# State-space attention and experts: four row buffers, and a new order for the side work

## The chip, the cores and the metric

The kernel runs on the 8 cores of one Trainium2 chip. Each core makes 512 rows of the output, and the cores don't talk to each other. The metric is the device time of the slowest core in microseconds (us). Engines: PE (TensorE), DVE (VectorE), ACT (ScalarE), POOL (GpSimd), SP (SyncE, which issues most DMAs).

## What is computed

The input is x, 2 sequences of 2,048 tokens by 256 channels. Each row is normalised over its channels, and then:

```python
xc = silu(causal_conv4(x_norm) + conv_b)              # depthwise, 4 taps
delta = softplus(xc @ Wd.T + bd)
Bm, Cm = xc @ Wb.T, xc @ Wc.T                         # 16 states each
h = exp(A * delta) * h + delta * xc * Bm              # per channel and state, over time
y = sum over the 16 states of h * Cm
x1 = x + ((y * sigmoid(x_norm @ Wg.T + bg)) @ Wo.T + bo)
out = x1 + top2_experts(norm(x1)) + shared_expert(norm(x1))
```

The experts are 8, with 352 hidden values and a squared ReLU; two of them are chosen for each token by a sigmoid score, and a shared one runs for all.

## The kernel before

Each core owns the last 512 tokens of what it reads, and reads up to 1,536 tokens ahead of them only for the state h at the border. The tokens are cut into four chunks of 512 (c = 0 to 3; chunk 3 is the core's own). The past is given in reverse order, so the state at the border is a plain sum: over the tokens t of exp(-a * R[t]) * u[t] * B[t], with R the running sum of delta and u = delta * xc. So no scan is needed there, but one product and one reduction for each state and channel. Channels lie on the partitions, in two halves h = 0, 1 of 128.

The heavy work is a row of 64 units, in this order on every engine:

- 16 near units (q = 0 to 15), one for each state n: chunk 0, both halves, 1,024 columns.
- 32 far units (q = 16 to 47), two for each state, one per half: chunks 1 and 2, 1,024 columns.
- 16 own units (q = 48 to 63): chunk 3. Here VectorE scans over the tokens, and the result is weighed by C and summed over the states on PE.

A unit has two operands. ScalarE makes the decay exp(-a * R) (`decay`, L883 and L887). The input u * B comes from one of three makers, by the tables `PE_INPUT` and `DVE_INPUT`: PE multiplies uT (u with tokens on the partitions) by a diagonal matrix of B, which spreads B over the channels on the way (`make_input`, L1475, or as a transpose at L1336 where ScalarE has scaled uT by B itself, `SCALED`); GpSimd (L683, L686) or VectorE (L1136, L1139) multiplies u by a row of B that a DMA has spread over all 128 partitions. VectorE then multiplies and sums both (`reduce`, L1147 near, L1150 far) or scans (`scan`, L1165). Diagonals are made by ScalarE (`DIAG_ACT`, L863, scaled ones L861) or by GpSimd (L645), into three buffers.

What has to be free before a unit: one operand lies in PSUM in one of three slots of two banks (banks 4 to 5, 6 to 7, 2 to 3; `slot_of`, q modulo 3), the other in a ring of five SBUF buffers (`ring`). Both are given free by the reduction that used them. The spread rows lie in `ROWS` = 2 buffers of 512 KB over all partitions (`Bb`), used in turn; a buffer is given free by the product that reads its row, and SP waits for that in `load_row` (L580) before it sends the next one (L585). Since SP issues in order, everything behind that row waits too.

The side work, which prepares the chunks, is put between the units by `STEPS`: a table that says for each engine ahead of which unit which step is done. Steps are `stats`, `std`, `shift`, `norm` (normalise), `turn` (transpose into `xpT` or `xoT`), `conv`, `silu`, `z` (projection for delta), `soft` (softplus), `delta`, `R`, `u`, `br` (projection to B and C rows, stored to DRAM by SP's `store`), `bt` (their transpose `BT`), `ut` (transpose of u), `gate`, `sigm`. PE's results of side steps go to banks 0 and 1 for the most part (`place`), and a step waits until the one before it in that bank is read. `silu` needs another function table on ScalarE than everything else: each change is an ACT_TABLE_LOAD.

In the own part GpSimd weighs the states of `POOL_C` (0 to 12) with rows of C (L694), VectorE the rest (L1179). PE transposes the former into sums with tokens on the partitions (L1509) and adds the latter as they are (L1514); in between ScalarE copies the token sums (L918) and PE turns them back (L1523). The 16 rows of C are loaded by SP in the order of `STEPS["sp"]` into 8 buffers; row n waits for the weighing of n - 8. The last two states are done in two halves of 256 tokens, so that gating, projection, second norm and experts of the first half begin early.

`JOB_FILL` and `INPUT_FILL` put matmuls on zeros ahead of a step (L1529), which compute nothing and keep PE busy while it waits.

## Time and profile before

| | us |
|---|---|
| median of 3 runs | 218.99 (218.87 to 220.16) |
| own time of the profiled execution | 221.37 |
| its span on core 1, the slowest | 219.6 |
| spans of the eight cores | 214.6 to 219.6 |
| busy on core 1: PE, DVE, ACT, POOL | 191.9, 177.0, 165.6, 108.2 |

The span runs from the first to the last instruction of a core; the time of an execution also holds what lies around it. The rows further down are of this one execution. A row of a timeline merges neighbours of one kind: start, duration, engine, line, operation, output from input, count, and in brackets how long the engine had been idle and what released it. Busy times of a stretch count time in which the engine ran at least one instruction.

### The profile page before, as it was taken

The numbers are of one execution on the slowest core, as the hardware profiler recorded it, in microseconds if no ns is written. First come the engines' busy times: TensorE is split into PE (matmuls) and PEld (weight loads), VectorE is DVE, ScalarE is ACT, GpSimd is POOL, SyncE is SP. The second block draws the span as 40 slices with busy tenths as digits, with TensorE's granted clock in tenths as the row PEclk, the third lists the DMA queues.
The fourth block names the chain that finished last, engine by engine and source line by source line (L and its number), as shares of the span: only waits on it lengthen the run. The fifth ranks groups of instructions, "written<-read, shape, count | busy, mean of one in ns | idle before, by whom it ended". The sixth has DMA issues, their size and how long they took to land.

```text
span 219.6 us, 3571 instructions; the slowest of 8 cores (214.6 to 219.6 us)
## 1 busy us (share of the span) xinstructions
PE 191.9 (87%) x1164; PEld 138.7 (63%) x1164; DVE 177.0 (81%) x353; ACT 165.6 (75%) x282; POOL 108.2 (49%) x71
## 2 busy tenths in 40 slices
PE   8989787968997996869989997999968869999993
PEld 2443344525854942366689877999956648866672
DVE  2895588999989985959889789999989655378883
ACT  2568899788976988769998499999994044398860
POOL 1121219275942098099999977999990000000000
PEclk9999999979999999999999999999999999999999
DMA  4928151999697522634333880586200000000003
GB/s 140 270 81 142 31 124 38 127 164 160 93 246 114 157 34 95 128 68 95 97 110 51 118 309 3 104 107 126 54 0 0 0 3 0 0 0 3 1 0 96
DMA packets 9442, 19.17 MB, mean 87 GB/s; under 512 B 1232, under 2 KB 3792, under 8 KB 9424
## 3 DMA queue, kind: packets, MB, share of 16 engines
q1 hardware_dynamic: 7552, 15.25, 31.0%
q0 software_dynamic: 1152, 3.15, 9.2%
q10 hardware_dynamic: 720, 0.55, 0.9%
q8 instruction: 9, 0.15, 0.3%
q14 instruction: 9, 0.07, 0.1%
HBM read 21.31 MB, written 0.79 MB: 101 GB/s over the span
## 4 chain that ended last, share of the span: by engine, by line
PE 53%; DVE 14%; issue 11%; DMA 8%; ACT 6%; POOL 5%; DVEq 0%; ACTq 0%; POOLq 0%; SPq 0%
PE banks L1475 18%; PE banks L1396 5%; PE banks L1618 5%; DMA Bb<-bc_far 4%; PE banks L1631 4%; PE banks L1509 4%; DVE ring L1150 3%; PE banks L1336 3%; PE banks L1608 3%; PE banks L1406 3%; PE banks L1601 2%; PE banks L1514 2%; POOL ring L683 2%; DMA xin<-x 2%; DVE xin L1165 2%
## 5 line engine op out<-in xcount | busy, mean ns | idle before, releaser
L1475 PE MATMUL banks<-diag,uT 128*128 128x128 f32 x512 | 62.0, 278 | 5.1 <-DVE ring L1150 4.4
L1475 PEld LDWEIGHTS banks<-diag,uT 128*128 128x128 f32 x512 | 59.7, 193 | 10.6 <-DVE ring L1150 7.8
L1150 DVE SCALAR_TENSOR_TENSOR ring<-banks,ring 128x1024 f32<-128x1024 f32 x32 | 38.0, 1221 | 9.4 <-POOL ring L683 6.4
L683 POOL TENSOR_TENSOR ring<-u,Bb 128x1024 f32<-128x1024 f32 x14 | 32.9, 2377 | 15.1 <-DMA Bb<-bc_far 9.3
L1165 DVE TENSOR_TENSOR_SCAN xin<-ring,h_first,banks 128x512 f32<-128x512 f32 (+1 forms) x20 | 23.1, 1206 | 0.9 <-ACT ring L887 0.6
L883 ACT ACTIVATE banks<-R,negA 128x1024 f32<-128x1024 f32 x16 | 17.7, 1115 | 5.6 <-DVE ring L1150 4.5
L1147 DVE SCALAR_TENSOR_TENSOR ring<-banks,ring 128x512 f32<-128x512 f32 x32 | 20.5, 682 | 1.0 <-POOL ring L686 0.6
L887 ACT ACTIVATE ring<-delta_own,negA 128x512 f32<-128x512 f32 x28 | 18.4, 708 | 0.0
L883 ACT ACTIVATE ring<-R,negA 128x1024 f32<-128x1024 f32 x16 | 17.3, 1137 | 0.0
L1396 PE MATMUL banks<-xc,wf 128*128 128x512 f32 x32 | 17.1, 661 | 0.0
L659 POOL TENSOR_TENSOR u<-delta,xc 128x512 f32<-128x512 f32 x6 | 7.6, 1269 | 18.3 <-DVE delta L1022 18.3
L645 POOL TENSOR_SCALAR_AFFINE_SELECT diag<-BT 128x1024 f32<-128x1024 f32 (+1 forms) x13 | 12.4, 961 | 7.6 <-ACT BT L793 7.5
L694 POOL TENSOR_TENSOR xn<-xin,xc 128x1024 f32<-128x1024 f32 x6 | 14.2, 2373 | 3.4 <-DVE xin L1165 3.1
L1314 DVE SCALAR_TENSOR_TENSOR u<-banks,share,u 128x256 f32<-128x256 f32 x30 | 13.0, 476 | 3.6 <-PE banks L1631 2.1
L863 ACT ACTIVATE diag<-ident,BT 128x128 f32<-128x128 f32 x48 | 15.1, 387 | 0.0
L940 ACT ACTIVATE xc<-banks 128x1024 bf16<-128x1024 f32 (+1 forms) x16 | 12.1, 807 | 2.1 <-PE banks L1618 2.1
L887 ACT ACTIVATE banks<-R,negA 128x512 f32<-128x512 f32 x18 | 11.6, 678 | 1.9 <-DVE ring L1147 1.2
L1529 PE MATMUL banks<-still 128*128 128x512 bf16 x42 | 12.0, 449 | 1.1 <-DVE still L959 1.1
L1385 PE MATMUL banks<-xpT,gate 128*128 128x512 f32 x24 | 10.9, 598 | 1.7 <-DVE xpT L1047 1.2
L1618 PE MATMUL banks<-xc,wuT 128*128 128x512 bf16 (+1 forms) x54 | 11.8, 355 | 0.0
L1631 PE MATMUL banks<-wdT,uT 128*128 128x256 bf16 x96 | 11.8, 273 | 0.0
L686 POOL TENSOR_TENSOR ring<-u,Bb 128x1024 f32<-128x1024 f32 x5 | 11.8, 2363 | 0.0
(167 smaller groups left out, 364.6 us busy)
## 6 DMA issues: line engine op xcount, KB each, us to landing
Bb<-bc_far SPq DMA_DIRECT2D x8, 512.0 KB, 5.0
xc<-bc_own SPq DMA_DIRECT2D x12, 256.0 KB, 6.6
wuT<-w_up POOLq DMA_DIRECT2D x4, 384.0 KB, 9.4
wdT<-w_down POOLq DMA_DIRECT2D x4, 384.0 KB, 10.9
Bb<-bc_near SPq DMA_DIRECT2D x3, 512.0 KB, 7.8
xin<-x SPq DMA_DIRECT2D x2, 512.0 KB, 9.3
more_c<-bc_own SPq DMA_DIRECT2D x4, 256.0 KB, 6.4
xpT<-w_tail SPq DMA_DIRECT2D x1, 776.0 KB, 7.8
```

The lines of the kernel that those rows point to most:

```text
L683: g.tensor_tensor(sum_in_sbuf(q), u[:, h, a:b], row, ALU.mult).then_inc(input_pool, 1)
L694: g.tensor_tensor(weighed(n), state(n), c_row(n).unsqueeze(1).broadcast_to([P, DH, CH]), ALU.mult).then_inc(weighted_p, 1)
L863: last = s.activation(diag[:, d % DIAGS, k * P:(k + 1) * P], ident[:], ACT.Copy, scale=BT[:, a // P + k, n:n + 1])
L883: last = s.activation(dst, R[:, h, a:b], ACT.Exp, scale=negA[:, h, n:n + 1])
L887: last = s.activation(both(dst)[:, i], src, ACT.Exp, scale=negA[:, i, n:n + 1])
L1147: last = v.scalar_tensor_tensor(out=both(drop)[:, i], in0=both(keep)[:, i], scalar=1.0, in1=both(drop)[:, i], op0=ALU.mult, op1=ALU.mult, ...
L1150: last = v.scalar_tensor_tensor(out=drop, in0=keep, scalar=1.0, in1=drop, op0=ALU.mult, op1=ALU.mult, accum_out=acc[:, 1, h, n:n + 1])
L1165: last = v.tensor_tensor_scan(state(n)[:, h, part], both(dec)[:, h, part], both(inp)[:, h, part], first, ALU.mult, ALU.add)
L1396: last = t.matmul(result("z", c, o), WdT[:, h, o * P:(o + 1) * P], xc[:, c, h], start=False, stop=(h == DH - 1))
L1475: last = t.matmul(sum_in_psum(q)[:, col:col + P], uT[:, a // P + k, i * P:(i + 1) * P], diag[:, d % DIAGS, k * P:(k + 1) * P], start=True, ...
L1618: last = t.matmul(up_bank(j)[:, part], wuT[:, e, h, j * P:(j + 1) * P], xb[:, h, part], start=(h == 0), stop=(h == DH - 1))
L1631: last = t.matmul(down_tile(e, k), hq[:, e % 2, j, k * P:(k + 1) * P], wdT[:, e, j, :], start=(j == 0 and k == told[0]), stop=False, skip_ ...
```

## The change

Tables and allocation rules change; the arithmetic stays. In order of the program:

- Rows: `ROWS` is 4. Buffers 0 and 1 are `Bb` as before, 2 and 3 are `xin[:, 1]` and `xin[:, 2]`, the x of chunks 1 and 2, free once these are normalised. A row takes the buffer that was used least recently (`row_buffer`). The own row may use only the two in `Bb`, as the states of the own part are written into `xin`.
- Makers: near 11 goes from VectorE to GpSimd; near 6 goes from PE to GpSimd, near 7 the other way. GpSimd makes the u of all chunks, as it did before, at other places.
- Diagonals: ScalarE makes near 7, far 0 and own 2, 3, 6 and 8 to 14 (10 of its own in the own part, 13 before); GpSimd makes near 4 and own 4, 5, 7 and 15 now, and own 2 no more. `SCALED` takes effect for own 2, 11, 13 and 14 (before 11 to 15). `DIAG_AHEAD` is 1 instead of 2.
- Weighing: GpSimd weighs state 13 too, so 14 states; `POOL_LAG` is 3, so its products stand three units later among its own diagonals.
- Side work: `STEPS` is re-sorted on all engines. The normalisations of chunks 0, 1 and 3, `br` 0, `ut` 2 and `turn` 3 go from VectorE to ScalarE; `turn` 0 and `bt` 2 go the other way. `silu` 2,0 and `silu` 2,1 of ScalarE have a decay between them now. `R_Z`, the list of running sums that take delta's lower bound from PSUM, is (0,1) and (1,0) for (0,0) and (0,1).
- PSUM: `BANK` names the bank of 14 side steps one by one, and slots of units are given least recently used first (`slot_at`), the third one from unit 2 on and until own 12.
- Fills: 38 on side steps instead of 7 (among them 7 ahead of `turn` 2, 13 ahead of `turn` 3), and 6 ahead of inputs of PE (3 at q = 16, 3 at q = 51; those named for 6 and 48 are not made by PE).
- SP sends the second part of the tail weights behind six far rows instead of ahead of the first, and the C rows in another order.

The helpers of `EARLY`, `PE_ROWS` and `NEAR_SBUF` come in too, with empty tables: nothing of them is issued.

```diff
-ROWS = 2
+ROWS = 4
-DVE_INPUT = {'near': (0, 5, 11, 15), 'far': (3,), 'own': ()}
+DVE_INPUT = {'near': (0, 5, 15), 'far': (3,), 'own': ()}
-DIAG_ACT = {'near': (4, 6), 'far': (0,), 'own': (3, 4, 5, 6, 7, 8, 9, 10, 11, 12, 13, 14, 15)}
+DIAG_ACT = {'near': (7,), 'far': (0,), 'own': (2, 3, 6, 8, 9, 10, 11, 12, 13, 14)}
-DIAG_AHEAD = 2
-SUM_LAG, WEIGH_LAG, POOL_LAG = 3, 1, 1
+DIAG_AHEAD = 1
+SUM_LAG, WEIGH_LAG, POOL_LAG = 3, 1, 3
-JOB_FILL = {('conv', 1, 1): 7}
-INPUT_FILL = {}
+JOB_FILL = {('turn', 2, 0): 7, ('z', 2, 0): 2, ('turn', 3, 0): 13, ('conv', 2, 1): 2, ('z', 1, 1): 5, ('gate', 3, 1): 5, ('conv', 0, 1): 2, ('bt', 3, 0): 2}
+INPUT_FILL = {6: 2, 48: 16, 51: 3, 16: 3}
-R_Z = ((0, 0), (0, 1))
+R_Z = ((0, 1), (1, 0))
...
     "sp": {
-        15: [("c", 0), ("c", 1), ("c", 2), ("c", 3), ("c", 4), ("c", 5), ("c", 6), ("c", 7), ("c", 8), ("c", 9), ("c", 10),
-            ("c", 11), ("c", 12), ("c", 13), ("c", 14), ("c", 15)],
+        14: [("store", 3), ("c", 2), ("c", 6), ("c", 0), ("c", 5)],
+        15: [("c", 7), ("c", 4), ("c", 3), ("c", 1), ("c", 12), ("c", 9), ("c", 8), ("c", 11), ("c", 13), ("c", 14),
+            ("c", 10), ("c", 15)],
...
+        slot_at = []
+        for q in range(len(units)):
+            free = range(3 if WIDE_FROM <= q < FIRST_OWN + LAST_WIDE else 2)
+            slot_at.append(min(free, key=lambda i: max([p for p, j in enumerate(slot_at) if j == i], default=i - 3)))
...
+        row_buffer = []
+        for part, n, count in loads:
+            free = range(2 if part == "own" else ROWS)
+            row_buffer.append(min(free, key=lambda i: max([g for g, j in enumerate(row_buffer) if j == i], default=i - ROWS)))
+
+        def rows_in(i):
+
+            return Bb[:, i] if i < 2 else xin[:, i - 1].rearrange("p k d -> p (k d)")
...
-                if g >= ROWS:
-                    before, first, rows_before = loads[g - ROWS]
+                if loads_before(g) and (early or parts_of(g) == 1):
+                    before, first, rows_before = loads[loads_before(g)[-1]]
...
+                if row_buffer[g] >= 2 and not loads_before(g) and (early or parts_of(g) == 1):
+                    for j in range(2):
+                        sp.wait_ge(normed[row_buffer[g] - 1][j], len(tiles_in(row_buffer[g] - 1, j)[0]))
```

How the instructions stand, first on ScalarE in the near part. L767 and L764 are silu of the two halves of a chunk, L774 and L776 softplus, L863 a group of diagonals, L887 a decay. Before, from the decay of near 5 to softplus of chunk 1:

```order
L887 ACTIVATE banks<-R,negA 128x512 x2
L767 ACT_TABLE_LOAD
L767 ACTIVATE xc<-u_own 128x512
L764 ACTIVATE xc<-banks,small_s 128x512
L731 ACT_TABLE_LOAD
L887 ACTIVATE ring<-R,negA 128x512 x2
L774 ACTIVATE spl<-banks 128x512
L776 ACTIVATE spl<-spl 128x512
```

The changed kernel, from ahead of the decay of near 5 to that of near 6 (L862 and L859 are silu, L869 and L871 softplus, L960 diagonals, L983 a decay):

```order
L862 ACT_TABLE_LOAD
L862 ACTIVATE xc<-u_own 128x512
L826 ACT_TABLE_LOAD
L983 ACTIVATE banks<-R,negA 128x512 x2
L859 ACT_TABLE_LOAD
L859 ACTIVATE xc<-banks,small_s 128x512
L960 ACTIVATE diag<-ident,BT 128x128 x4
L826 ACT_TABLE_LOAD
L983 ACTIVATE banks<-R,negA 128x512 x2
```

Two loads of the table have become four.

Second, the rows on SP from the first store of B and C to the last far row. `bc_near` and `bc_far` are the rows in DRAM, `Bb` and `xin` the buffers. Before:

```order
L570 DMA bc_near<-bcT 32x512
L585 DMA Bb<-bc_near 128x1024
L585 DMA Bb<-bc_near 128x512 x2
L585 DMA Bb<-bc_near 128x1024 x2
L585 DMA Bb<-bc_near 128x512
L570 DMA bc_far<-bcT 32x512
L609 DMA eb_r<-rows 128x8
L611 DMA xpT<-w_tail 128x512
L611 DMA xpT<-w_tail 128x1552
L570 DMA bc_far<-bcT 32x512
L585 DMA Bb<-bc_far 128x1024 x8
```

The changed kernel:

```order
L664 DMA Bb<-bc_near 128x1024
L664 DMA Bb<-bc_near 128x512
L690 DMA eb_r<-rows 128x8
L692 DMA xpT<-w_tail 128x512
L636 DMA bc_far<-bcT 32x512 x2
L664 DMA xin<-bc_far 128x1024 x2
L664 DMA Bb<-bc_far 128x1024 x2
L664 DMA xin<-bc_far 128x1024 x2
L692 DMA xpT<-w_tail 128x1552
L664 DMA Bb<-bc_far 128x1024 x2
```

The far rows go to `xin` and `Bb` in pairs, and the large weight load stands between the sixth and the seventh.

Third, GpSimd at the beginning of the own part. L686 (L779 in the changed kernel) is an own input, L645 (L728) a group of diagonals, L694 (L787) a weighing. Before:

```order
L645 AFFINE_SELECT diag<-BT 128x512
L686 TENSOR_TENSOR ring<-u_own,Bb 128x1024 x2
L694 TENSOR_TENSOR xn<-xin,xc 128x1024 x2
L694 TENSOR_TENSOR pb_more<-xin,xc 128x1024
L694 TENSOR_TENSOR xn<-spl,xc 128x1024
```

The changed kernel:

```order
L779 TENSOR_TENSOR ring<-u_own,Bb 128x1024 x2
L728 AFFINE_SELECT diag<-BT 128x512
L787 TENSOR_TENSOR xn<-xin,xc 128x1024
L728 AFFINE_SELECT diag<-BT 128x512
L787 TENSOR_TENSOR xn<-xin,xc 128x1024
L787 TENSOR_TENSOR pb_more<-xin,xc 128x1024
L728 AFFINE_SELECT diag<-BT 128x512
L787 TENSOR_TENSOR xn<-spl,xc 128x1024
```

Two groups of diagonals now stand between the weighings of the first four states, and a third further down.

## Rows read from the trace of the kernel before

**Rows 1.** The cores: span and mean granted TensorE clock.
```profile
core 1: 219.6 us, clock 0.992
core 3: 214.6 us, clock 0.992
```

**Rows 2.** Busy time by stretch on core 1, instructions in brackets.
```profile
core 1: us, PE busy (x) PEld busy (x) DVE busy (x) ACT busy (x) POOL busy (x), PEclk, DMA share, GB/s
25.05:74.50 49.45, 41.79 (x214) 26.21 (x213) 44.41 (x97) 42.26 (x75) 24.18 (x20) 0.97 0.70 128
74.50:130.64 56.14, 49.66 (x312) 36.67 (x312) 45.14 (x76) 46.85 (x50) 47.72 (x26) 1.00 0.49 116
130.64:172.47 41.83, 37.78 (x312) 35.48 (x311) 39.53 (x38) 36.44 (x84) 30.60 (x13) 1.00 0.31 53
172.47:219.60 47.13, 41.05 (x254) 30.89 (x254) 31.12 (x86) 25.14 (x46) 0.00 (x0) 1.00 0.04 12
73.76:128.49 54.73, 48.25 (x309) 36.38 (x308) 43.80 (x75) 45.44 (x49) 45.90 (x26) 1.00 0.47 107
133.24:164.26 31.02, 29.01 (x256) 28.21 (x256) 30.48 (x26) 31.02 (x73) 30.59 (x13) 1.00 0.42 69
```

**Rows 3.** Timeline of GpSimd on core 1.
```profile
76.79 9.33 POOL L683 TENSOR_TENSOR ring<-u,Bb 128x1024 f32<-128x1024 f32 x4 [9.25 <-DMA Bb<-bc_far]
...
92.96 4.69 POOL L683 TENSOR_TENSOR ring<-u,Bb 128x1024 f32<-128x1024 f32 x2 [5.80 <-DVE ring L1150]
...
125.00 0.66 POOL L645 TENSOR_SCALAR_AFFINE_SELECT diag<-BT 128x512 f32<-128x512 f32 x1
...
161.89 2.37 POOL L694 TENSOR_TENSOR xn<-xin,xc 128x1024 f32<-128x1024 f32 x1
```

**Rows 4.** DMAs on core 1: all far rows, and landing of the C rows.
```profile
Bb<-bc_far SPq DMA_DIRECT2D x8, 512.0 KB, 5.0
...
DMA to landing us min/median/max: 4.2/6.6/9.7
```

**Rows 5.** Timeline of GpSimd on core 3.
```profile
87.81 4.69 POOL L683 TENSOR_TENSOR ring<-u,Bb 128x1024 f32<-128x1024 f32 x2 [2.04 <-DMA Bb<-bc_far]
...
128.64 2.35 POOL L694 TENSOR_TENSOR xn<-xin,xc 128x1024 f32<-128x1024 f32 x1 [3.46 <-DVE xin L1165]
```

**Rows 6.** Timeline of VectorE on core 1.
```profile
23.76 1.26 DVE L1035 TENSOR_TENSOR_SCAN R<-delta,R,banks 128x512 f32<-128x512 f32 x1
...
46.50 2.90 DVE L1038 TENSOR_TENSOR_SCAN R<-one,R,delta 128x512 f32<-128x512 f32 x1
...
68.54 1.28 DVE L1038 TENSOR_TENSOR_SCAN R<-one,R,delta 128x512 f32<-128x512 f32 x1
...
77.39 1.22 DVE L1150 SCALAR_TENSOR_TENSOR ring<-banks,ring 128x1024 f32<-128x1024 f32 x1
```

**Rows 7.** Timeline of ScalarE on core 1.
```profile
34.55 1.26 ACT L863 ACTIVATE diag<-ident,BT 128x128 f32<-128x128 f32 x4
...
43.53 1.28 ACT L767 ACT_TABLE_LOAD   x1
44.83 0.63 ACT L767 ACTIVATE xc<-u_own 128x512 f32<-128x512 f32 x1
...
52.09 1.08 ACT L749 ACTIVATE xn<-xin,shift,rstd 128x256 f32<-128x256 f32 x2
...
55.60 1.01 ACT L797 COPY uT<-banks 128x1024 f32<-128x1024 f32 x1
...
73.18 1.29 ACT L887 ACTIVATE banks<-R,negA 128x512 f32<-128x512 f32 x2
...
166.49 1.07 ACT L918 COPY R<-banks 128x512 f32<-128x512 f32 x2 [0.49 <-PE banks L1509]
```

**Rows 8.** Timeline of PE on core 1.
```profile
128.63 1.90 PE L1529 MATMUL banks<-still 128*128 128x512 bf16 x8
...
170.47 1.03 PE L1514 MATMUL banks<-pb_more,ident 128*128 128x256 f32 x4
```

**Rows 9.** Timeline of VectorE on core 3.
```profile
123.40 1.22 DVE L1150 SCALAR_TENSOR_TENSOR ring<-banks,ring 128x1024 f32<-128x1024 f32 x1 [0.65 <-ACT ring L883]
```

255 lines of the change are left out of this document (173 added, 82 removed).

## The prediction

> **What bounds the kernel now.** I read the cores first: the slowest, core 1, needs 5.0 us longer than core 3 on the same program at the same granted clock [rows 1]. Then the busy time by leg of core 1 [rows 2]. The cuts are ScalarE's first decay (25.05), the end of its decay for state 15 of the near part (74.5), the first scan of the own part (130.64), and the first gating of the sum over states (172.47), behind which come the projection and the experts (47.13 us). I call the legs start, near, far, own and tail. In no leg does one engine carry the time alone: near has VectorE at 44.4 of 49.45 us and ScalarE at 42.3, far has PE 49.7, GpSimd 47.7, ScalarE 46.9 and VectorE 45.1 of 56.1, own has VectorE 39.5 of 41.8. So a lighter VectorE helps only until the next engine is reached, and I looked at the waits in each leg.
>
> In far, VectorE stands for GpSimd's products, and GpSimd for rows: 9.25 us for the first far row, 5.80 us more before 92.96 [rows 3]. The profile puts the second wait down to VectorE; but that multiply needs row 4, which can only be sent when row 2's buffer is read out at 86.1, and a far row takes 5.0 us from issue to landing [rows 4], so I take it for the row. Core 3 shows what that is worth: VectorE begins far at the same time there, but GpSimd waits 2.04 us in place of 5.80 and weighs its first state at 128.64, where core 1 does so at 133.24, where the stretch of its products begins [rows 2, 5]. Those 4.6 us are nearly the whole difference of the two spans. Two row buffers make the kernel pay for the speed of its DMAs.
>
> **The change, leg by leg** (on the profiled execution: span 219.6, own time 221.4 us, that is 2.4 us over the median of 218.99; I take the change in us from the span and put it on the median).
>
> Start. The batch statistics of chunk 3 and both deltas of chunk 0 now stand ahead of the running sums R of chunk 0 on VectorE, and ScalarE copies `br` 0. Before, the second R ran from 23.76 for 1.26 us [rows 6]; now two R scans follow the second delta at about 23.2, so the first decay comes at 25.7 at best. The first of them is of the form with `one`, which took 2.90 us where GpSimd was multiplying and 1.28 us where GpSimd was idle [rows 6], and GpSimd makes `u` 0 at that time: 27.3 at worst. I take 26.5, that is +1.5 us.
> The Trainium skill (SBUF — State Buffer, "Who interferes with whom") says that a VectorE operation with two SBUF inputs and a GpSimd operation that reads SBUF shut each other out for a whole instruction; the trace agrees with 2.90 against 1.28 us. By it the move to the PSUM form helps chunk 1 by what it costs chunk 0.
>
> Near. VectorE sheds one multiply (near 11) and two copies (`uT` 2, `xoT`), at about 1.2 us each, which is what 1,024 columns take in the far reduction at 77.39, one normalisation of two tiles, and the stretch of the scan of R (1,0), 2.90 − 1.26 = 1.6 [rows 6]: some 6 us. It can't keep them, as ScalarE is 2 us behind it and is given most of that work. To ScalarE's 42.26 us come two more table loads at 1.28 each (silu of chunk 2 now stands on both sides of a decay), the copy of `uT` 2 (1.01) and two tiles of normalisation (1.08); off go one group of diagonals (1.26) and one small copy of `BT`, which I put at 0.3 [rows 2, 7]. That is 45.4 us from 26.5 on. ScalarE was idle for 49.45 − 42.26 = 7.2 us of the leg. Its waits are for PE and VectorE, which will be ahead of it more often; I walked its steps in order against the PE steps that feed them and find 3.1 us left (before silu of chunk 1, before softplus of chunk 2, and small ones). So near ends at 26.5 + 45.4 + 3.1 = 75.0; bounds 71.9 (no idle) to 79.1 (all of it). VectorE then has one near reduction and is at the first far one at 76.5, where it was at 77.39 [rows 6]: only 0.9 us of its 6 are left.
> A page by itself: the Trainium skill (ScalarE: Activation LUTs, "What ACT_TABLE_LOAD costs") gives 2.66 us for a switch of tables, a drain included; here a load of 1.28 us at 43.53 has the silu start at 44.83 behind it [rows 7], so I go by 1.28.
>
> Far. Rows 1 to 4 go to four buffers and are sent without a wait for products, so GpSimd's 5.80 us go, and its first wait shrinks as `br` 2 comes some 2 us earlier. What is late next is PE: from 73.76 to 128.49 it was busy for 48.25 of 54.73 us [rows 2] with 16 far inputs and the side work of chunk 3. The order of that side work changes, its amount does not. There are 3 fills ahead of the first far input and 7 behind it (5 at the second gate, 2 at `bt` 3); a fill took 0.24 us at the end of far (8 in 1.90) [rows 8], so 1.7 us. The first far input starts at about 74.7, as ScalarE's eight diagonals for it are made last. Of 6.5 us of idle I keep 1.2 at the PSUM slots. That gives 74.7 + 48.25 + 1.7 + 1.2 = 125.8 for the last input, less 0.9, as each stretch ahead of a wait counts some 0.2 us of PE emptying as busy and most waits are gone, and 1.6 for the last reduction and the first state: 126.5, against 130.64. GpSimd needs its 47.7 us from 74.6 on, 122.3, plus 1.2 for two DMA issues: it is hidden, by 3 us. The eight PSUM places that move and `gate` 0 ahead of far 3 lie inside this sum and I give them nothing; if a place is not free, 1 us each is what a ScalarE step costs [rows 7].
>
> Own. VectorE's weighing of state 13 goes (1.2 us), ScalarE makes 10 groups of diagonals for 13. VectorE scans a state in 2.35 us and is now no longer the last: GpSimd has 14 products. Before, 13 took from 133.24 to 164.26, 31.02 us, with under 0.5 us of rest [rows 2], 2.36 to 2.37 each [rows 3]. Now: first one 2.6 behind the first scan, 14 × 2.36 = 33.0, three groups of diagonals of its own inside the chain at 0.6 [rows 3], together 37.4; and 0.6 for the new order of the C rows: C 12 is issued ahead of C 9 and C 8 and waits for state 4's product, so C 8 is third in a queue where a C row took 4.2 us at best and 6.6 at the median [rows 4], some 1.3 us behind the one before each; it would be there 7.7 us after state 4's product, and GpSimd asks for it after three products, 7.1 us. Then PE sums state 13 (0.9), ScalarE copies the tokens (two copies in 1.07, so 0.5 to the first), PE turns them back (1.0) and adds the two halved states (0.9 each) [rows 7, 8]: 42.2 against 41.83 [rows 2]. I take 42.2, +0.4. Both ends: −0.7 if C 8 is there in time and the diagonals fall into gaps, +3.4 if it takes the longest landing of a C row, 9.7 us [rows 4], behind an issue 0.8 us after state 4.
>
> Sum: 126.5 + 42.2 + 47.1 = 215.8 for a span of 219.6, −3.8 us. On the median: 218.99 − 3.8 = 215.2 us.
>
> **Rivals.**
> 1. ScalarE keeps up in near. For it: its idle time is waiting, and everything it waits for moves earlier. Then near ends 3.1 us sooner and far with it: 212.1.
> 2. The near leg eats the gain. ScalarE's 7.2 us of idle stay, since its waits are answers to its own last step (softplus to delta to projection), so near ends at 79.1, 4.1 later; far still gains by the rows: 219.3, no change.
> 3. Slower: ScalarE becomes the bound of near and far both. It begins 1.5 us later, carries 3.1 us more in near and 1.0 (`xoT`) in far, and keeps all its idle, 7.2 and 9.3 us. Near ends at 79.1, far 56.14 + 1.0 later at 136.2 where it was 130.64, +5.6, and own +0.4: 225.0. It decides from the point where near ends beyond 75 and VectorE in far waits for decays rather than products. Against it: on core 3, where rows come fast, VectorE's longest wait in far for a decay was 0.65 us [rows 9].
> 4. The page's 2.66 us for a switch: two more switches at 1.38 above the row, by a drain that this trace does not show, so near is 2.8 later: 218.0.
> That four buffers do nothing, as DMAs are too slow for any number, I leave out: a row of 5.0 us feeds two products of 2.35 us and what GpSimd does between them.
>
> **How the numbers follow.** Forecast 0.48; rival 1 0.20; rival 2 0.18; rival 3 0.12; rival 4 0.02. A measurement of this kernel tells about 1% from no change, 216.8 to 221.2. Faster: 0.44 of the forecast, all of rival 1, 0.04 of rival 2, 0.68. Same: 0.04, 0.12 and 0.02, 0.18. Slower: 0.02 of rival 2 and rival 3, 0.14. The range goes from 210.5 (rival 1, with C 8 in time, 1.1 less, and half of far's 1.2 us of idle gone) to 219.3 (rival 2), which leaves out most of rival 3 and a little below. The forecast's own range is 213.0 to 216.8.
>
> **What would show it.** In the profile after: first decay near 26.5; ScalarE with 45 us in near, and near's last decay at 75; no wait of GpSimd over 1 us for a row behind its first far one, and the legs of cores 1 and 3 alike to 2 us; PE with under 2 us of idle in far and the first own scan at 126.5; in own GpSimd's products back to back and the last one ending after VectorE's scan of state 13. I am wrong if near ends at 79 with ScalarE idle in it (rival 2), if VectorE waits for decays all through far (rival 3), or if GpSimd stands for C 8 by several us.

## The result and the profile after

The changed kernel takes 228.3 us (median of 4 runs, 227.4 to 229.2), beside 219.6 us of the kernel before in the same comparison: ratio 1.041, 95% interval 1.032 to 1.049. It is slower; forecast were 215.2 us in a range of 210.5 to 219.3. (Medians are of all runs and ratios of the undisturbed ones; single disturbed runs occur here and in e1, e5, e9, e14 and e18, and two of four in e4 and e16, for which the two good times are given and no ratio.) The profiled execution took 229.2 us; its cores:

```profile
...
core 1: 219.7 us, clock 1.000
core 2: 227.2 us, clock 0.977
core 3: 227.4 us, clock 0.977
```

(Core 0 and cores 4 to 7: 222.3, 225.1, 221.0, 223.1 and 227.0.) The best core is at 219.7 us where the best of before had 214.6 [rows 1], and the spread is 7.7 us instead of 5.0. So two losses are to be explained: some 5 us on every core, and some 3 us more on the slowest. The legs with the same cuts as before, first core 1, then core 3 (answering to the first four of [rows 2]):

```profile
core 1: us, PE busy (x) PEld busy (x) DVE busy (x) ACT busy (x) POOL busy (x), PEclk, DMA share, GB/s
27.19:78.20 51.01, 44.23 (x231) 26.84 (x230) 40.94 (x94) 45.07 (x75) 28.66 (x20) 1.00 0.61 100
78.20:131.22 53.02, 50.91 (x325) 38.15 (x324) 45.42 (x75) 49.17 (x56) 49.73 (x27) 1.00 0.56 147
131.22:173.01 41.79, 38.73 (x325) 36.16 (x323) 38.39 (x36) 31.69 (x68) 35.57 (x19) 1.00 0.16 52
```
```profile
26.94:80.10 53.16, 47.18 (x231) 28.54 (x229) 40.94 (x94) 45.18 (x75) 28.68 (x20) 0.94 0.57 104
80.10:136.84 56.74, 52.77 (x325) 39.66 (x324) 47.91 (x75) 49.17 (x56) 47.65 (x27) 0.97 0.55 129
136.84:180.34 43.50, 38.78 (x325) 36.11 (x323) 38.68 (x37) 31.67 (x68) 36.82 (x19) 1.00 0.19 50
180.34:227.40 47.06, 41.06 (x254) 30.89 (x254) 31.13 (x86) 25.14 (x46) 0.00 (x0) 1.00 0.04 12
```

ScalarE's work in near is 45.1 us, as forecast (45.4). Its idle time is not: 5.9 us on core 1 and 8.0 on core 3, where 3.1 were forecast. Where that idle lies (timeline of ScalarE, then of VectorE, core 3, near):

```profile
40.77 0.60 ACT L869 ACTIVATE spl<-banks 128x512 f32<-128x512 f32 x1 [1.36 <-PE banks L1507]
...
46.60 1.28 ACT L859 ACT_TABLE_LOAD   x1
49.22 0.69 ACT L859 ACTIVATE xc<-banks,small_s 128x512 f32<-128x512 f32 x1 [1.34 <-PE banks L1496]
...
74.70 1.01 ACT L894 COPY uT<-banks 128x1024 f32<-128x1024 f32 x1 [2.18 <-PE banks L1447]
75.61 1.09 ACT L844 ACTIVATE xn<-xin,shift,rstd 128x256 f32<-128x256 f32 x2
76.61 2.43 ACT L960 ACTIVATE diag<-ident,BT 128x128 f32<-128x128 f32 x8
78.94 1.29 ACT L983 ACTIVATE banks<-R,negA 128x512 f32<-128x512 f32 x2
```
```profile
80.26 0.69 DVE L1258 SCALAR_TENSOR_TENSOR ring<-banks,ring 128x512 f32<-128x512 f32 x1 [3.22 <-ACT banks L983]
```

ScalarE stands 2.18 us for the turned `u` of chunk 2, and a normalisation and eight diagonals are queued behind that copy; VectorE, full to the end of near before, idles 3.22 us for the decay of state 15. The 2.18 and 3.22 us appear on core 1 as 2.17 and 3.21, at full clock, so they belong to the order. Behind the copy TensorE is late too (timeline of PE, core 1, end of near):

```profile
71.68 1.09 PE L1447 MATMUL banks<-ident,u 128*128 128x128 f32 x8 [0.38 <-DVE BT L1156]
73.96 2.99 PE L1650 MATMUL banks<-still 128*128 128x512 bf16 x13 [1.19 <-ACT uT L894]
76.79 1.03 PE L1447 MATMUL banks<-ident,xn 128*128 128x128 f32 x8
77.66 0.81 PE L1650 MATMUL banks<-still 128*128 128x512 bf16 x3
78.31 3.73 PE L1596 MATMUL banks<-diag,uT 128*128 128x128 f32 x32
```

The first far input begins at 78.31, not at 73.76 as before [rows 2]; 13 fills and 3 more lie ahead of it, 3.8 us. Little of that reaches VectorE: behind the late near reduction it waits another 0.70 us for this input on core 1 (first far reduction at 80.37) and 0.69 on core 3.

What core 3 has on top in near goes with the clock (windows 34 to 42 us, core 3 and core 1). Five of the eight cores show a mean of 0.62 to 0.79 there, part of it at the 1.2 GHz level; cores 0, 1 and 5 stay at 2.4 GHz. Before, one core of eight was below 1.00 there (core 6, 0.79). TensorE had stood 0.82 and 1.53 us just before on core 3, 0.83 and 1.66 on core 1, so these waits alone do not tell the cores apart:

```profile
34.00:42.00 8.00, 6.47 (x20) 3.74 (x19) 7.89 (x13) 6.56 (x11) 6.62 (x6) 0.62 0.85 164
```
```profile
34.00:42.00 8.00, 6.26 (x41) 4.88 (x42) 7.78 (x14) 7.89 (x13) 7.01 (x6) 1.00 0.88 147
```

And the rows of B, for which the change adds two buffers, come no earlier than before, and later on most cores (SyncE, then GpSimd, core 3; `bc_far<-bcT` are the stores of chunks 1 and 2):

```profile
65.86 0.33 SPq L690 DMA_DIRECT2D eb_r<-rows  x1
66.25 0.58 SPq L692 DMA_DIRECT2D xpT<-w_tail  x1
66.89 4.76 SPq L636 DMA_DIRECT2D bc_far<-bcT  x2
73.05 0.81 SPq L664 DMA_DIRECT2D xin<-bc_far  x2
74.04 2.19 SPq L664 DMA_DIRECT2D Bb<-bc_far  x2
```
```profile
71.45 0.59 POOL L738 DMA_DIRECT2D wdT<-w_down  x1
...
80.28 9.34 POOL L776 TENSOR_TENSOR ring<-u,xin 128x1024 f32<-128x1024 f32 x4 [8.23 <-DMA xin<-bc_far]
...
99.83 2.38 POOL L776 TENSOR_TENSOR ring<-u,xin 128x1024 f32<-128x1024 f32 x1 [3.54 <-DVE ring L1261]
...
133.93 4.70 POOL L779 TENSOR_TENSOR ring<-u_own,Bb 128x1024 f32<-128x1024 f32 x2 [3.10 <-DMA Bb<-bc_own]
...
160.64 2.38 POOL L787 TENSOR_TENSOR pb_more<-xin,xc 128x1024 f32<-128x1024 f32 x1 [1.35 <-DMA xc<-bc_own]
```

The 5.80 us of [rows 3] are gone, as forecast, but GpSimd's first far product is at 77.4 to 81.9 on the eight cores instead of 74.4 to 77.0. On core 3 that is 5.9 us, in two parts. The load goes out at 73.05 instead of 70.47, since ScalarE's copy of `br` 2, which the store of chunk 2 waits for, stands at 70.64 instead of 68.06. (The store of chunk 1 is late too, at 66.89 for 56.34, behind `tail` 0, which waits for `halo` 3 in unit 12; but it has landed by 69.48, so the row doesn't wait for it.) And the landing takes longer: the four far loads leave within 3.2 us, and the first two take 7.0 and 7.9 us; before, on core 3, the first took 3.7. On core 1 the load goes out at 71.18, earlier than the 71.49 of before, and takes 8.0 us for 5.1. One more transfer is in flight then: the changed order of GpSimd, in a point that the list of the change leaves out, sends the third part of the experts' `down` weights (`wdT`, 384 KB) at 69.6 to 71.5 on these two cores, landing at 75.9 and 76.3. Before, all four parts had been sent by 61.0 and had landed by 71.2.

Last, GpSimd and VectorE. The first near products on core 2 (VectorE, GpSimd) and on core 1:

```profile
32.16 3.38 DVE L1250 TENSOR_TENSOR ring<-u,Bb 128x1024 f32<-128x1024 f32 x1
```
```profile
31.64 2.81 POOL L779 TENSOR_TENSOR ring<-u,Bb 128x1024 f32<-128x1024 f32 x1 [4.93 <-DMA Bb<-bc_near]
```
```profile
32.96 1.23 DVE L1250 TENSOR_TENSOR ring<-u,Bb 128x1024 f32<-128x1024 f32 x1 [0.38 <-DMA Bb<-bc_near]
```
```profile
33.01 3.40 POOL L779 TENSOR_TENSOR ring<-u,Bb 128x1024 f32<-128x1024 f32 x1 [5.96 <-DMA Bb<-bc_near]
```

Who comes second waits: 3.38 instead of 1.23 us for VectorE, or 3.40 instead of 2.36 for GpSimd. Before, the two began 1.9 to 2.3 us apart. This is the rule of the Trainium skill (SBUF — State Buffer, "Who interferes with whom") that the prediction used for the scans of R only; the trace agrees here as well. In far GpSimd's products meet VectorE's constant (a tiny cast) and its two products (core 3):

```profile
87.49 2.15 DVE L1188 CAST iota_e<-iota_i 128x8 f32<-128x8 int32 x1
...
90.70 2.31 DVE L1247 TENSOR_TENSOR ring<-u,Bb 128x1024 f32<-128x1024 f32 x1
...
94.08 3.29 DVE L1247 TENSOR_TENSOR ring<-u,Bb 128x1024 f32<-128x1024 f32 x1
```

### The profile page after: what moved, and what is told of

It is laid out like the page before. It is cut to its first block, busy times and chain, and to the rows that moved or that the text cites. A ratio compares the mean times of both kernels' runs of the same rounds, so it can differ in the third digit from the quotient of the medians.

```text
span 227.4 us, 3651 instructions; the slowest of 8 cores (219.7 to 227.4 us)
## 1 busy us (share of the span) xinstructions
PE 202.4 (89%) x1209; PEld 144.8 (64%) x1209; DVE 173.5 (76%) x342; ACT 168.8 (74%) x277; POOL 119.8 (53%) x77
## 4 chain that ended last, share of the span: by engine, by line
PE 50%; DVE 12%; issue 11%; POOL 10%; DMA 10%; ACT 4%; POOLq 1%; SPq 1%; DVEq 0%; ACTq 0%
PE banks L1596 14%; PE banks L1507 7%; PE banks L1742 5%; PE banks L1755 4%; DMA xc<-bc_own 3%; PE banks L1517 3%; POOL xn L787 3%; DMA xin<-x 3%; PE banks L1496 3%; POOL ring L776 3%; DVE ring L1261 3%; DMA Bb<-bc_near 3%; PE banks L1732 2%; DVE ring L1247 2%; PE banks L1725 2%
## 5 line engine op out<-in xcount | busy, mean ns | idle before, releaser
L1596 PEld LDWEIGHTS banks<-diag,uT 128*128 128x128 f32 x528 | 63.8, 199 | 9.5 <-DVE ring L1261 6.2
L1596 PE MATMUL banks<-diag,uT 128*128 128x128 f32 x528 | 65.9, 284 | 3.9 <-DVE ring L1261 3.8
L776 POOL TENSOR_TENSOR ring<-u,xin 128x1024 f32<-128x1024 f32 x8 | 18.8, 2364 | 12.9 <-DMA xin<-bc_far 8.2
L1650 PE MATMUL banks<-still 128*128 128x512 bf16 x79 | 21.2, 410 | 4.4 <-DVE xin L1276 1.4
L742 POOL TENSOR_TENSOR u<-delta,xc 128x512 f32<-128x512 f32 x6 | 9.5, 1584 | 19.6 <-DVE delta L1118 19.6
L983 ACT ACTIVATE ring<-delta_own,negA 128x512 f32<-128x512 f32 x28 | 18.1, 709 | 0.0
L1650 PEld LDWEIGHTS banks<-still 128*128 128x128 bf16 x79 | 7.8, 105 | 14.4 <-issue 3.3
L787 POOL TENSOR_TENSOR xn<-xin,xc 128x1024 f32<-128x1024 f32 x7 | 16.5, 2362 | 0.5 <-DMA xc<-bc_own 0.3
L728 POOL TENSOR_SCALAR_AFFINE_SELECT diag<-BT 128x512 f32<-128x512 f32 (+1 forms) x17 | 15.9, 937 | 0.0
L776 POOL TENSOR_TENSOR ring<-u,Bb 128x1024 f32<-128x1024 f32 x6 | 14.2, 2369 | 1.1 <-DVE ring L1261 1.1
L1036 ACT ACTIVATE xc<-banks 128x1024 bf16<-128x1024 f32 (+1 forms) x16 | 12.1, 806 | 2.2 <-PE banks L1742 2.1
L779 POOL TENSOR_TENSOR ring<-u,Bb 128x1024 f32<-128x1024 f32 x4 | 10.5, 2622 | 5.8 <-DMA Bb<-bc_near 5.8
L960 ACT ACTIVATE diag<-ident,BT 128x128 f32<-128x128 f32 x36 | 11.3, 388 | 1.7 <-PE banks L1596 1.4
L983 ACT ACTIVATE banks<-R,negA 128x512 f32<-128x512 f32 x18 | 11.6, 679 | 0.4 <-DVE ring L1258 0.3
```

Source lines behind the costliest of these rows:

```text
L728: g.affine_select(out=dst, in_=values, compare_op=ALU.is_equal, fill=0.0, base=0, pattern=[[0, count], [-1, P]], channel_multiplier=1).the ...
L776: g.tensor_tensor(sum_in_sbuf(q), u[:, h, a:b], row, ALU.mult).then_inc(input_pool, 1)
L787: g.tensor_tensor(weighed(n), state(n), c_row(n).unsqueeze(1).broadcast_to([P, DH, CH]), ALU.mult).then_inc(weighted_p, 1)
L983: last = s.activation(both(dst)[:, i], src, ACT.Exp, scale=negA[:, i, n:n + 1])
L1596: last = t.matmul(sum_in_psum(q)[:, col:col + P], uT[:, a // P + k, i * P:(i + 1) * P], diag[:, d % DIAGS, k * P:(k + 1) * P], start=True, ...
L1650: t.matmul(bank, still[:], still[:, 0:1].broadcast_to([P, CH]), start=start, stop=start, skip_group_check=True)
```

## The experiments

All were timed beside the kernel before (medians of 219.0 to 219.8 us). "Old tables" are the numbers and orders of the kernel before, put into the changed file, whose helpers serve both. The marks of one profiled execution of each, lowest and highest of eight cores, in us:

| kernel | time, ratio [95%] | first near reduction behind first `delta` | GpSimd's first far product | first far reduction | first own scan | far reduction to own scan |
|---|---|---|---|---|---|---|
| before | 219.6 | 11.4–11.8 | 74.4–77.0 | 77.3–78.1 | 126.0–130.6 | 48.8–53.3 |
| after | 228.3, 1.041 [1.032, 1.049] | 12.0–14.2 | 77.4–81.9 | 80.1–85.0 | 131.2–138.5 | 50.8–54.7 |
| e1 near before | 224.0, 1.020 [1.016, 1.025] | 11.4–12.7 | 74.4–78.9 | 78.8–81.6 | 130.1–133.1 | 50.8–52.1 |
| e2 far before | 229.3, 1.045 [1.041, 1.050] | 12.3–14.2 | 76.7–82.8 | 80.5–84.8 | 131.3–139.0 | 50.8–54.3 |
| e3 four rows | 222.4, 1.015 [1.009, 1.021] | 11.4–12.8 | 74.6–79.0 | 77.3–79.7 | 126.9–132.0 | 49.5–53.4 |
| e4 fills | 225.0 and 227.9 | 12.1–14.2 | 78.3–82.3 | 80.6–83.2 | 131.7–136.5 | 50.8–54.1 |
| e5 br 2 early | 223.5, 1.019 [1.012, 1.026] | 11.4–12.4 | 71.8–74.3 | 80.3–81.6 | 129.0–131.6 | 48.8–50.1 |
| e6 and four rows | 223.7, 1.023 [1.016, 1.030] | 11.4–12.9 | 70.2–74.6 | 80.7–82.9 | 130.4–132.9 | 48.8–50.2 |
| e7 after, br 2 early | 231.1, 1.056 [1.049, 1.062] | 12.4–14.2 | 74.0–78.6 | 83.8–87.8 | 135.4–139.4 | 51.6–51.7 |
| e8 start before | 226.9, 1.037 [1.031, 1.042] | 12.6–14.2 | 77.9–82.9 | 80.3–83.7 | 132.9–135.4 | 50.8–53.4 |
| e9 after, two rows | 230.5, 1.051 [1.041, 1.061] | 14.0–14.2 | 77.2–81.9 | 81.3–85.9 | 132.2–138.4 | 50.8–54.6 |
| e10 e7, no far fills | 229.9, 1.050 [1.042, 1.058] | 12.4–14.2 | 73.8–79.8 | 83.2–86.5 | 135.0–138.2 | 51.6–52.7 |
| e11 br 2 in unit 13 | 220.2, 1.006 [1.002, 1.009] | 11.4–12.0 | 73.6–76.4 | 78.0–80.5 | 126.8–130.0 | 48.8–51.1 |
| e12 four rows, held | 221.9, 1.011 [1.004, 1.018] | 11.4–11.5 | 74.7–77.6 | 77.3–78.2 | 127.0–131.5 | 49.6–53.3 |
| e13 first far row alone | 218.9, 1.000 [0.997, 1.004] | 11.4–11.8 | 73.2–76.1 | 76.5–78.2 | 125.3–128.6 | 48.8–50.9 |
| e14 four rows, singly | 221.0, 1.011 [1.004, 1.019] | 11.4–11.6 | 74.4–75.8 | 77.3–78.5 | 126.3–129.0 | 48.8–51.1 |
| e15 all mended | 228.1, 1.039 [1.033, 1.045] | 12.0–12.2 | 77.7–79.3 | 80.4–81.7 | 131.2–137.7 | 50.8–56.6 |
| e16 one wait | 225.1 and 226.9 | 12.0–12.9 | 76.7–80.5 | 79.7–82.5 | 131.8–134.6 | 50.8–52.9 |
| e17 steps back | 230.9, 1.053 [1.044, 1.062] | 12.3–14.2 | 77.9–83.1 | 84.6–88.7 | 136.2–140.3 | 51.6 |
| e18 silu joined | 228.4, 1.038 [1.027, 1.049] | 12.2–14.2 | 77.4–82.9 | 80.7–83.8 | 132.5–137.6 | 50.8–54.6 |

**e1 and e2: which half?**

```
e1: STEPS of all engines for units 0..15, near tables, near fills: old;  units 16.. new; ROWS = 4
e2: STEPS for units 0..15: new;  units 16.., far and own tables, C order, POOL_C, POOL_LAG: old; ROWS = 4
```


> The changed kernel with the start and the near leg (all engines' order of units 0 to 15, near tables, fills and bank places) of the kernel before; its far, own and C orders, four row buffers and 14 states stay. Theory A (the loss is made in the start and the near leg): the first far reduction stands at 77 to 78.5 as before, the own scans start at 127 to 129, time 216 to 219. Theory B (the loss is made in the far leg, where GpSimd and VectorE hold each other up and TensorE carries 13 + 16 + 6 fills): own scans start at 131 or later, time 222 to 226.

> The changed kernel with the far, own and C orders and tables of the kernel before (no fill of 13 or 16, 13 states by GpSimd, one state's lag); its own start and near leg and four row buffers stay. Theory A (loss made in start and near): the first far reduction stays at 80 to 85, the clock still falls between 34 and 42 us on several cores, own scans start at 130 to 134, time 222 to 226. Theory B (loss made in the far leg): time 218 to 221.

e1 gives back half of the loss, e2 nothing. So the start and the near leg make the larger part. The times that the theories gave hold only for theory B in e1 (224.0); e2's 229.3 lies above both. But e1 is still 2% slower than before, and its first far reduction is at 78.8 to 81.6, later than theory A has it: the old near leg isn't the old one in this surrounding. 16 new fills stand at its end, and it has four row buffers.

**e3, e9: the row buffers.**

```
e3 (old tables)          e9 (changed kernel)
-ROWS = 2                -ROWS = 4
+ROWS = 4                +ROWS = 2
```


> The kernel before with nothing changed but four row buffers. Theory 1 (the far leg waits for rows that wait for buffers): the cores that started their own scans at 129 to 131 start them at 126 to 127 as the others, the slowest core gains 2 to 3 us, time 216 to 217.5. Theory 2 (the rows are hidden, or each transfer is late for another reason): no change, 218.5 to 220.

> The changed kernel with two row buffers instead of four, all else kept. Theory R (with four buffers SyncE sends four near loads at once, they share the DMA engines, and the first near row lands 1 to 1.3 us later on some cores): first near reduction 1 to 2 us earlier on the slow cores, time 225 to 227. Rival (four buffers pay in the changed order, which hides the late first row): 229 to 231, with waits of GpSimd for far rows.

Both theories of e3 missed: four buffers alone cost 1.5%. Three places show it. Before, VectorE waited 0.32 us for the first near row on core 1; now three cores wait 0.9 to 1.2 us (core 4):

```profile
32.18 1.23 DVE L1236 TENSOR_TENSOR ring<-u,Bb 128x1024 f32<-128x1024 f32 x1 [1.24 <-DMA Bb<-bc_near]
```

and the first far load takes 5.6 to 6.1 us to land on these. Third, and this tests what the prediction said of the rows: behind its first far product GpSimd waits for no row any more, on any core, and the far leg is as long as before, 49.5 to 53.4 us for 48.8 to 53.3. A GpSimd that doesn't pause meets both products of VectorE in far, which took 1.4 to 2.0 and 1.2 us before and take 1.9 to 2.2 and 3.3 now on all eight cores (core 1):

```profile
87.28 2.13 DVE L1233 TENSOR_TENSOR ring<-u,Bb 128x1024 f32<-128x1024 f32 x1
...
90.49 3.29 DVE L1233 TENSOR_TENSOR ring<-u,Bb 128x1024 f32<-128x1024 f32 x1
```

With e3 as the base, e1 and e2 can be priced: to the 222.4 us of four buffers alone the new far and own orders add 1.6 us (224.0, intervals that overlap) and the new start and near order 6.9 (229.3, well outside).

e9 shows that the effects don't add. In the changed order the first near row lands sooner, GpSimd's product begins beside VectorE's convolution of chunk 1 (three operations, 4.29 us on core 0 where core 1 of the changed kernel has 2.33) or just ahead of VectorE's product, all eight cores are at 14.0 to 14.2 behind `delta`, and GpSimd waits 4.1 to 5.2 us for a later far row. The rival's time holds.

**e12, e13, e14: transfers in flight.** SyncE sends a load only when an earlier one has landed.

```
+if g in {2: 0, 3: 1}:                              # e12, rows 4
+if g in {7: 6}:                                    # e13, rows 2
+if g in {2: 0, 3: 1, 7: 6, 8: 7, 9: 8}:            # e14, rows 4
+    sp.wait_ge(row_loaded[...], 16 * ...)          # the landing of that load
```


> The kernel before with four row buffers, in which SyncE sends the third near load only when the first has landed and the fourth when the second has. Theory R (four loads in flight at once cost the 2.7 us of the run with four row buffers alone): first near reduction 11.4 to 11.8 us behind the first softplus difference on all cores, time 219 to 220.5. Rival (four buffers cost for another reason): 221.5 to 223 again.

> The kernel before (two row buffers) with one wait added on SyncE: the second far load is sent only when the first has landed. Theory D (loads sent together share the DMA engines and land together, so the first far row, on which GpSimd waits 7 to 9 us, comes late): issue to landing of the first far load 3 to 3.5 us on all cores instead of 3.9 to 5.5, GpSimd's first far product at 73.5 to 75, own scans at 125.5 to 128.5, time 216.5 to 218.3. Rival (the landing is late for another reason, or the second row is then late): 219 to 221, GpSimd waiting for the second row at 78 to 80.

> The kernel before with four row buffers and loads held on SyncE: third and fourth near load until the first and second have landed, each of the first four far loads until the one before has landed. Theory D: first far row at 73.5 to 75 on all cores, own scans at 126 to 128.5 (a first product 52 us ahead), time 217 to 219, so that the whole 2.7 us of four row buffers was loads in flight together. Rival: 221 to 222.5 again.

e12 does what theory R says for the first near row (11.4 to 11.5 on all cores) but not for the time: the far rows are still late on six cores (core 4):

```profile
77.59 4.69 POOL L764 TENSOR_TENSOR ring<-u,xin 128x1024 f32<-128x1024 f32 x2 [9.25 <-DMA xin<-bc_far]
```

e14 holds these as well: the first far load lands in 3.7 to 4.6 us (e3 3.8 to 6.1), GpSimd's first far product is at 74.4 to 75.8 on every core and the own scans start at 126.3 to 129.0 instead of 126.9 to 132.0. That loads sent together delay the first of them is shown by these landings and by the marks of both. In the time the gain over e3 is 1.4 us (219.3, 219.9, 222.1 and 223.2 us beside 221.7 to 224.0) with intervals that overlap, so how much of the 1.5% it is stays open. e13 is the same on two buffers and is worth nothing that can be measured.

**e5, e6, e7, e11: is the far leg set by its first row?** In the traces of before, after and e1 to e4 the own scans come 51 to 57 us behind GpSimd's first far product, which waits 6.7 to 9.4 us, nearly always for a row. The row can be no earlier than the store of chunk 2, so `br` 2 was moved.

```
e5 (old tables, ROWS 2), e6 (ROWS 4), e7 (changed kernel):
-pe 14 or 13: ("br", 2, 0)    act 14: ("br", 2, 0)
+pe 10:       ("br", 2, 0)    act 11: ("br", 2, 0)
e11 (old tables): +pe 13: ("z", 2, 1), ("br", 2, 0) in bank 0;  act as before
```


> The kernel before (two row buffers) with one edit: the rows of B and C of chunk 2 (br 2 on TensorE, its copy on ScalarE) are made in the units 10 and 11 of the near leg instead of 14, so that the store of chunk 2, and with it the load of the first far row, goes out some 10 us earlier. Theory L (own scans start a fixed 51.7 to 53.9 us after GpSimd's first far product, and that waits 7 to 9 us for a row that its buffer does not hold back but the late store): the first far product stands at 70 to 73, all cores start the own scans at 125 to 127.5, time 214.5 to 216.5. Rival M (with two buffers the load then waits for the last near rows): first far product at 74 or later as before, 218.5 to 220.5. Rival N (the far leg is set by TensorE or VectorE): the row is early and the time stays at 218.5 to 220.

> The same with four row buffers. Theory L: four buffers are worth something only once the store is early: first far product at 69 to 72, time 1 to 2 us under that of two buffers. Rival: as with two buffers within 1 us, or slower by the 2.7 us that four buffers alone cost (218 to 219).

> The changed kernel with br 2 made and copied in units 10 and 11 instead of 13 and 14. Theory L: the first far product stands 5 us or more earlier (73 to 77), the own scans start 50.8 to 52 us behind the first far reduction on all cores, time 223.5 to 226. Rival N: no change, 227 to 229.

> The kernel before with br 2 on TensorE right behind z 2,1 in unit 13 (in the bank of z 2,0) instead of unit 14; ScalarE's order is kept. ScalarE's wait of 1.49 us at 68.06 for br 2 goes and the first far row is asked for 1 to 1.5 us earlier, while z 2,0 is not delayed as in the runs with br 2 in unit 10. If own scans start 51.7 to 53.9 us behind GpSimd's first far product, that product stands at 73.5 to 76 and the time is 217.5 to 219; if the near leg's end is what it is paid with (inputs 13 and 14 of TensorE later), 219.5 to 221.

In e5 the row came nearly as early as theory L says (71.8 to 74.3), and the far leg went to 48.76 us on five of eight cores, 50.1 at most, so most of its spread was the late row. The time rose all the same, above all three theories, since near was paid with (e5, core 3: PE, VectorE, GpSimd):

```profile
57.84 1.90 PE L1504 MATMUL banks<-xc,wf 128*32 128x512 f32 x4
```
```profile
65.29 0.69 DVE L1105 SCALAR_TENSOR_TENSOR delta<-spl,banks 128x512 f32<-128x512 f32 x1 [2.15 <-ACT spl L858]
...
74.71 2.21 DVE L1237 TENSOR_TENSOR ring<-u,Bb 128x1024 f32<-128x1024 f32 x1
```
```profile
72.46 3.38 POOL L763 TENSOR_TENSOR ring<-u,Bb 128x1024 f32<-128x1024 f32 x1 [2.90 <-DMA Bb<-bc_far]
```

The 1.9 us of `br` 2 stand ahead of `z` 2,0, so `delta` 2,0 is 2.1 us later (65.29 for 63.15), and GpSimd's early product now meets VectorE's product of near 15: 2.21 for 1.22 us. e11 keeps the first of these small and still gains nothing. In e6 four buffers are worth nothing with the early store either, and e7's 231.1 us lies above both of its theories.

e5 and e7 give the nearest comparison of the two far orders, each with its first row early: 48.76 us on five cores against 51.60 on all eight. The waits and VectorE's two products (core 0 of e7):

```profile
DVE ring L1254 <- PE banks L1589: 7.1, 7, 3.2
```
```profile
L1240 DVE TENSOR_TENSOR ring<-u,Bb 128x1024 f32<-128x1024 f32 x2 | 6.1, 3060 | 0.0
```

In e5 these are 2.0 us of waits and two products of 1.24 us. The products alone take 3.6 us more of VectorE's time, so they would suffice for the 2.84 us. But no run changed them alone, and e9 speaks against it: there they take 1.22 us each on all eight cores of the changed order, and the far leg is 50.8 to 54.6 us all the same, with 4.1 to 5.2 us of GpSimd waiting for a row. What in the new far order costs the 2.84 us stays open.

**e10: or the fills?**

```
e7, and:
-JOB_FILL: ('turn', 3, 0): 13, ('gate', 3, 1): 5, ('bt', 3, 0): 2     -INPUT_FILL: 16: 3, 48: 16, 51: 3
```


> The changed kernel with the early br 2 (as in the run of that name: 231.1 us, far leg 51.60 us on seven cores) and without the fills that the change put into the far leg and behind it: 13 ahead of turn 3, 3 ahead of the first far input, 5 ahead of gate 3,1, 2 ahead of bt 3 (and 3 ahead of the input of own 3). Theory F (these fills are the 2.8 us by which the far leg is longer than the 48.76 us of the kernel before with early br 2): far leg 48.8 to 50, first far reduction up to 2 us earlier, time 226 to 228.5. Rival G (GpSimd's and VectorE's order sets the 51.60): far leg 51.3 to 51.9, time 229.5 to 231. Rival H (without fills the clock falls): granted clock of most cores under 0.97 and time 231 or more.

Rival G holds, with some of H: the far leg stays at 51.6 to 52.7, the clock of the cores is 0.96 to 0.98, and the first far reduction, behind the place of the 13 and 3 fills, comes 0.9 us sooner in the mean of the cores. So the fills aren't the 2.84 us.

**e4: the clock.**

```
+JOB_FILL: ('conv', 1, 1): 7, ('ut', 0, 0): 4, ('z', 1, 0): 4
```


> The changed kernel with TensorE kept busy between 29 and 37 us: the 7 fills ahead of conv 1,1 put back, 4 ahead of ut 0 and 4 ahead of z 1,0. Theory C (the fall of the granted clock to 0.62 between 34 and 42 us makes the slowest cores late): every core keeps 1.00 there, the first far reduction stands at 80 to 81.5 on all eight, time 221 to 223.5. Rival (the order of the near leg, not the clock): cores spread as before the edit, time 226 to 229.

The clock is back on seven cores (core 3 below, 34 to 42 us; core 2 is at 0.79 there, and the eight whole executions at 0.99 to 1.00), and theory C's number for the first far reduction holds on five cores only. The time is 225.0 and 227.9 us, some 2 of 8.7 us if two times are enough to tell. The fall of the clock is real, but it isn't what makes the kernel slow: the slowest core of this trace, core 3, is at 1.00 in this window and still needs 226.0 us, 54.1 of them in far.

```profile
34.00:42.00 8.00, 5.29 (x24) 2.80 (x25) 7.78 (x14) 5.80 (x12) 6.51 (x6) 1.00 0.65 140
```

**e8: the start.**

```
STEPS[pe, act, dve][0], R_Z for chunk 0: old;  from unit 1 on: new
```


> The changed kernel with the start of the kernel before (the order ahead of unit 0 on TensorE, ScalarE and VectorE, and VectorE's scans of R of chunk 0 in their old form); the near leg from unit 1 on is the changed one. Theory S (start): first near reduction at 31.5 to 33 again, first far reduction 79 to 80.5, time 224 to 226. Theory O (the order within the near leg costs most): first near reduction a little earlier, the near leg as long as in the changed kernel (46 to 49 us) and clock falls between 34 and 42, time 226.5 to 228.5.

1.4 us of 8.7 come back, less than theory S has it, and theory O's time holds: the start alone is a small part.

**e16, e15: the two first products, and all suspects at once.**

```
e16: +if q == 1: pool.wait_ge(input_dve, 1)
e15: e16, the waits of e14, the fills of e4, and sp 6: ("store", 1), ("tail", 0), ("store", 2)
```


> The changed kernel with one wait: GpSimd's product of near state 1 starts when VectorE's product of state 0 is done. Theory P (the two products, started within 0.5 us of each other, share a way to SBUF, and on half of the cores VectorE's takes 3.38 instead of 1.23 us): VectorE's product 1.2 to 1.3 us on every core, first near reduction 12.0 to 12.7 us behind the first softplus difference on all, time 226 to 228, the spread between cores smaller. Rival (GpSimd's product then comes 1 to 2 us later and unit 1 waits for it): 228 or more.

> The changed kernel with the four suspects mended together: loads held as in the run with four buffers and single far loads; store 1 of SyncE ahead of tail 0 (which waits for halo 3, moved to unit 12 by the change); GpSimd's first near product behind VectorE's; fills of 7, 4 and 4 ahead of conv 1,1, ut 0 and z 1,0. If these make the loss outside the far order: first near reduction 12.3 to 12.6 us behind the first softplus difference, first far product at 76.5 to 78, own scans at 129.5 to 132, time 221 to 223.5. If the loss is in what the orders themselves set (far leg of 50.8 to 52.4 from the first far reduction, near leg of 47): 225 to 228.

In e16 VectorE's product takes 1.22 or 1.23 us on every core, and the 14.2 of the marks is gone. The times, 225.1 and 226.9, lie under all four of the changed kernel, which agrees with theory P but is too little for an interval. e15 makes the cores alike up to far: first far reduction at 80.4 to 81.7 at a clock of 0.99 to 1.00. That is the order's own price, 3 us over before, with three of the four suspects out of it. The fourth, late rows, is not: though each of the first four far loads now waits for the landing of the one before, the first takes 6.3 to 7.0 us, where e14 in the old order has 3.7 to 4.6. So in the changed order the four loads sent together aren't the cause of the slow landing, or not alone. The `wdT` load, in flight until 74.2 to 77.5 here and landed by 69.9 in e14, is the transfer that is there besides. e1 and e2, both with four buffers, differ in the same way: 4.0 to 5.9 us with the weights landed, 6.0 to 7.8 with them in flight. But no run moved this load alone, so that it is the cause is argued and not shown. Then far spreads out to 56.6 us, for which the held loads or GpSimd's long waits (6.9 us on core 2) may stand; it was not told apart. The time is that of the changed kernel.

**e17, e18: ScalarE in near.**

```
e17: -act 15: ("ut", 2, 0), ("norm", 3, 0); 17: ("turn", 3, 0)    +dve 14: ("norm", 3, 0); 15: ("ut", 2, 0), ("turn", 3, 0)
e18: -act 5: ("silu", 2, 0)                                       +act 6: ("silu", 2, 0), ("silu", 2, 1)
```


> The changed kernel with three steps given back to VectorE where they were before: normalisation of chunk 3's first half (unit 14), the copies of ut 2 and of turn 3 (unit 15). Theory Q (ScalarE stands 2.17 us for TensorE's ut 2 with a normalisation and eight diagonals queued behind, and VectorE idles 3.21 us at the end of near for the decay of state 15): that idle goes under 0.5 us, ScalarE's last near decay and the first far reduction come 1.5 to 3 us earlier (77.5 to 79.5 on cores whose clock holds), time 225.5 to 227. Rival (VectorE's three steps, 3.4 us, take their place): within 1 us of 228.3.

> The changed kernel with silu 2,0 of ScalarE moved from unit 5 to unit 6, directly ahead of silu 2,1, as the two stood before the change: two table loads of 1.28 us and the wait for conv 2,1 between them (0 to 1.34 us) go. Theory T (ScalarE sets the near leg, so what it sheds is gained): first far reduction 2 to 3 us earlier, 77.5 to 80, time 225 to 226.5. Rival (the wait for conv 2,1 grows or softplus of chunk 1 and what hangs on it become the path): under 1 us, 227.5 to 229.

e17 is 2.5 us slower than the changed kernel, outside both ranges: VectorE now stands for `turn` 3, which TensorE turns only behind 13 fills, with the last near reduction queued behind it (core 2):

```profile
85.34 1.23 DVE L1132 COPY xoT<-banks 128x1024 f32<-128x1024 f32 x1 [6.35 <-PE banks L1440]
```

So e17 doesn't show what the three steps cost on ScalarE; for that the 13 fills would have had to go too, and no run did both.

e18 removes two table loads and the wait between them, and ScalarE waits for a PSUM place instead (core 2); from the first near to the first far reduction it is 46.0 us at best, as in the changed kernel (46.1):

```profile
44.30 1.30 ACT L977 ACTIVATE banks<-R,negA 128x512 f32<-128x512 f32 x2 [3.12 <-DVE ring L1252]
```

So ScalarE's 45 us of work don't set the near leg.

## Why the prediction was wrong

Its five cuts, forecast and measured on core 1 (the best) and core 3 (the slowest): first decay 26.5, measured 27.2 and 26.9; near's last decay done 75.0, 78.2 and 80.1; first far reduction 76.5, 80.4 and 82.3; own scans 126.5, 131.2 and 136.8; gating 168.7, 173.0 and 180.3; end 215.8, 219.7 and 227.4.

- **Start.** Right within its bounds (+1.5 forecast, +1.9 to +2.1 against core 1 of before). Missed was the next step: the new order also puts the first products of VectorE and GpSimd at one moment, up to 2.2 us on some cores. The prediction applied the rule to R alone.
- **Near, the step that failed first.** The sum "45.4 + 3.1" had the work right and the idle wrong, 5.9 and 8.0. I walked ScalarE's steps against TensorE's as if these were where they stood before. TensorE is busy without a gap from 48.0 to 71.3 us on core 1 with 7 fills among it, and `ut` 2 comes 1.9 us later than before (71.68 for 69.75), so that the copy given to ScalarE waits 2.17 us. The edit that sheds VectorE's work thereby makes VectorE idle for 3.2 us. e18 shows that less work on ScalarE is not gained. From the first near to the first far reduction the best cores, 1 and 5, need 46.1 us, where before it was 45.3 to 46.2, and the other six need 47.7 to 49.3: the 6 us that VectorE sheds buy nothing on any core. That the wait for `ut` 2 is what ends near late is read from the trace of one order; no run took it away without adding another. What came is near to rival 2 in its end (78.2 for 79.1), on the best core; I gave it 0.18.
- **The fills.** "3 fills ahead of the first far input and 7 behind it" left out the 13 at `turn` 3, though they were in the list of the change and stand ahead of that input. Their size was right (13 in 2.99 us), but only some 0.7 us of them reaches the first far reduction. e10 is 1.2 us faster than e7 without these, the 3 and those behind, with intervals that overlap.
- **Rows.** "GpSimd's 5.80 us go" was right, but what it was said to be worth was not: the reading that these waits are nearly the whole 4.6 us between the cores, and that "two row buffers make the kernel pay", fails in e3, where the waits are gone on all cores and the far legs are as before. "Its first wait shrinks as `br` 2 comes some 2 us earlier" was wrong: ScalarE's copy of `br` 2 came 0.6 us later on core 1 and 2.6 on core 3, and the wait is 9.3 and 8.2 us, where these cores had 9.3 and 7.0. I took 5.0 us for a landing that was measured with two loads in flight; with four, and the weights beside them, it was 5.5 to 8.0. That four buffers might cost something I did not weigh. I had ruled out only that they do nothing.
- **Far.** Bound by TensorE, as said: 50.9 of 53.0 us busy on core 1, 49.95 forecast. The leg from the first far reduction is 50.85 us on core 1 (50.0 forecast) and 54.6 on core 3. The sum has no term for VectorE's two products, which take 2.2 us each on core 1 and 2.31 and 3.29 on core 3 beside GpSimd's; behind them GpSimd waits 3.54 us on core 3. The clock falls there too (0.97 in the mean of the leg). How the 3.7 us between these cores divide among the two is not shown, and e9, with both products at 1.22 us, still has legs of up to 54.6.
- **Own and tail.** 41.8 to 43.5 for 42.2, and 46.7 to 47.1 for 47.1. C 8, for which the sum had 0.6 us, cost nothing on six cores and 1.35 us on core 3 (1.33 on core 2), the two slowest. On core 3 a further 0.28 us went for another C row, and together this is nearly all of the 1.7 us by which its own leg is longer than core 1's: on all eight cores the gating comes 4.8 us behind GpSimd's last product. Ahead of the own scans GpSimd also stood 3.1 us for the own row on core 3, which I had not looked at; its load took 10.2 us to land there, 3.6 before.
- **Rival 3** had the sign and 3 us less than the loss, by another mechanism: VectorE did not wait for decays all through far.
- **One core for eight.** The time is the slowest core's, and all that is added is added where cores differ: rows, products that meet, the clock. The forecast put its change in us from core 1 on the median and made the spread smaller; it grew from 5.0 to 7.7.

What adds up from this: core 1 is 3.9 us over the forecast, 3.2 of it by near's end. The slowest core has 7.7 more: 1.9 in near, where its clock fell, 3.7 in far, 1.7 in own (C rows), 0.4 in the tail. Placed by experiments are four row buffers (2.7 us, e3) and the new start and near order (6.9 us, e2 against e3). Open is what within that order it is, as no single repair of the changed kernel takes more than some 2 us off. In e15, e17 and e18 a wait that was removed came back as another, and nothing here tells which of the four engines' orders would have to change together.

No version was found that beats the kernel before; e13 equals it.

## What to carry to other kernels

Moving a step to an idle engine moves everything behind it in that engine's queue under that step's wait: look up when its input is made in the new order, not in the old one. More buffers let more transfers fly at once, and the first one, which somebody waits for, can land later for it; and an engine that no longer pauses for a row meets others that its pauses had kept clear. Buffers pay where the load is held by a buffer and not by the store ahead of it. Where the time is that of the slowest core, judge an edit on all of them: here the best core lost 5 us and the slowest 8.

## What was not expected of the hardware

- The first far load of 512 KB, from issue to landing on the eight cores: 3.7 to 5.2 us before, with one other sent 2.5 to 3.4 us behind it; 3.7 to 4.6 sent singly (e14); 3.8 to 6.1 with three others right behind it (e3); 5.5 to 8.0 in the changed kernel, with three others and a load of weights in flight; 6.3 to 7.0 sent singly with the weights in flight (e15).
- A cast of 8 columns on VectorE took 0.17 us on all cores of e7, 0.14 before, and 0.17 to 2.23 us in the changed kernel, where it stands among GpSimd's products.
- The same program's cores fall into few, sharply cut patterns: 12.0 to 12.5 or 14.2 us to the first reduction, and 51.8, 55.1, 55.9 or 56.6 to 56.7 us from GpSimd's first far product to the own scans. The 14.2 are the three cores whose first near row landed by 31.7 us; on the others it landed at 32.1 or later.
- Fills that brought core 3's clock back from 0.62 to 1.00 between 34 and 42 us came with a time some 2 us shorter in the mean of two runs (225.0 and 227.9 us), of which one lies among those of the changed kernel.
